# Output tiles in groups of four, and a step's matmuls in three groups with their own waits

### What does this kernel compute?

```python
def layer0(x, adapter_ids, W, b, A_all, B_all):
    A, Bw = A_all[adapter_ids], B_all[adapter_ids]
    h = jnp.einsum('bsd,brd->bsr', x, A)
    return jnp.einsum('bsd,od->bso', x, W) + b + jnp.einsum('bsr,bor->bso', h, Bw)

def layer1(x, adapter_mapping, W, b, As, Bs):
    A, Bm = As[adapter_mapping], Bs[adapter_mapping]
    h = jnp.einsum('bti,bir->btr', x, A)
    return jnp.einsum('bti,oi->bto', x, W) + b + 2.0 * jnp.einsum('btr,bro->bto', h, Bm)

x = x + layer0(x, ...)
x = x + layer1(x, ...)
```

### What was edited?

The order of a pass's 16 steps goes from pairs of output tiles (m0 h0, m1 h0, m0 h1, m1 h1, ...) to fours (m0 to m3 with h0, then m0 to m3 with h1, then m4 to m7 the same way), but for the first pass. Evictions, the adapter's extra matmuls, and the splits and loads for them, move to the steps that this allows, as do the sums and splits of the next pass's moving operands. A step waits for w_hi, does its four high x high matmuls, then the four high weights x low, then waits for w_lo and does the four with low weights. Waits for moving operands stand before the first use, of the high and the low part apart. The number of matmuls and all tile sizes stay.

```diff
@@ -31,9 +31,9 @@
 UP = {M3: (1, 0, +1), M4: (0, 1, +1), M7: (0, 2, -1), M6: (1, 2, +1)}
 
 
-UP_AFTER = {M3: (5, 6, 7, 9, 11, 12, 14, 15), M7: (2, 3, 6, 7, 10, 11, 14, 15)}
-B_SPLIT_AT = {M3: (2, 3, 6, 7, 9, 10, 12, 13), M7: (-1, 1, 4, 5, 8, 9, 12, 13)}
-B_LOAD_AT = {M3: (-2, -1, 3, 4, 7, 8, 10, 11), M7: (-3, -2, 1, 2, 5, 6, 9, 10)}
+UP_AFTER = {M3: (5, 6, 7, 8, 12, 13, 14, 15), M7: (4, 5, 6, 7, 12, 13, 14, 15)}
+B_SPLIT_AT = {M3: (2, 3, 6, 7, 10, 11, 13, 14), M7: (1, 2, 5, 6, 9, 10, 13, 14)}
+B_LOAD_AT = {M3: (-2, -1, 3, 4, 7, 8, 11, 12), M7: (-2, -1, 2, 3, 6, 7, 10, 11)}
 for late, early in ((M4, M3), (M6, M7)):
     for table in (UP_AFTER, B_SPLIT_AT, B_LOAD_AT):
         table[late] = table[early]
@@ -82,8 +82,18 @@
     GROUPS = KT // 4
 
 
-    ORDER = [(2 * mp + mm, h) for mp in range(MH // 2) for h in range(2) for mm in range(2)]
-    FREED = {h: max(j for j, (_, hh) in enumerate(ORDER) if hh == h) for h in range(2)}
+    PAIRS = [(2 * mp + mm, h) for mp in range(MH // 2) for h in range(2) for mm in range(2)]
+    FOURS = [(4 * mq + mm, h) for mq in range(MH // 4) for h in range(2) for mm in range(4)]
+
+    def order(q):
+
+        return PAIRS if q == 0 else FOURS
+
+    def freed(q, h):
+        return max(j for j, (_, hh) in enumerate(order(q)) if hh == h)
+
+    def finished(q, m):
+        return order(q).index((m, 1))
 
 
     N_UPD = [len(pr[5]) for pr in PRODUCTS]
@@ -106,13 +116,9 @@
     BIAS_AT = {blk: next((i, u) for i, u, s in t if s > 0) for blk, t in TOUCHES.items()}
 
 
-    EVICT = {}
-    for i in range(NPROD):
-        for m in range(MH):
-            at = 4 * (m // 2) + 3 + m % 2
-            if i in (M4, M3):
-                at = UP_AFTER[i][m] + 1
-            EVICT.setdefault((i, at % STEPS, at // STEPS), []).append(m)
+    def evict_at(q, m):
+
+        return 1 + (UP_AFTER[q % NPROD][m] if q % NPROD in (M4, M3) else finished(q, m))
 
     def evictions(g):
 
@@ -120,7 +126,7 @@
         out = []
         for late in (1, 0):
             if 0 <= q - late < NQ:
-                out += [(q - late, m) for m in EVICT.get(((q - late) % NPROD, j, late), [])]
+                out += [(q - late, m) for m in range(MH) if evict_at(q - late, m) == j + late * STEPS]
         return out
 
     UPS = [i for i in range(NPROD) if i in UP]
@@ -138,9 +144,9 @@
         return out
 
 
-    X_SUM_AT = (3, 5, 7, 9, 10, 14, 15, 15)
-    X_HI_AT = (4, 6, 14, 14, 15, 15, 16, 16)
-    X_LO_AT = (4, 6, 14, 14, 15, 15, 16, 16)
+    X_SUM_AT = (3, 4, 9, 10, 11, 13, 14, 15)
+    X_HI_AT = (4, 5, 12, 12, 13, 14, 16, 16)
+    X_LO_AT = (4, 5, 12, 12, 13, 14, 16, 16)
 
 
     X_SUM_FIRST = (10, 11, 12, 13, 14, 14, 15, 15)
@@ -457,7 +463,7 @@
         def slot_free_step(n):
 
             q, k = divmod(n, KH)
-            return q * STEPS + FREED[k // KS] + 1
+            return q * STEPS + freed(q, k // KS) + 1
 
         def f(ap):
             return ap.bitcast(fp32)
@@ -556,7 +562,7 @@
             def load_w(s):
                 q, j = divmod(s, STEPS)
                 pl, i = divmod(q, NPROD)
-                m, h = ORDER[j]
+                m, h = order(q)[j]
                 r = s % RAW
                 w_t = w_source(pl)
                 if q == M3:
@@ -1171,7 +1177,7 @@
                 if i in UP and pl >= PRE:
                     dve.wait_ge(up_done, b_unit(q, m) + 1)
                 else:
-                    dve.wait_ge(step_done, q * STEPS + ORDER.index((m, 1)) + 1)
+                    dve.wait_ge(step_done, q * STEPS + finished(q, m) + 1)
                 bank = shaped(pl, bank_of(q, m)[:, :])
 
                 if q == M5 and m == 0:
@@ -1420,6 +1426,8 @@
                                 pe.wait_ge(c_reduced, u // 2 * 2)
                             else:
                                 pe.wait_ge(h_lo_ready, u - PRE * 2)
+                    if k == KS:
+                        pe.wait_ge(x_lo_ready, (q + 1) * KH)
                     cols = a_split[:, k, :, :].rearrange("p c n -> p (c n)")
                     end = k == KH - 1 and which == 1
                     nc.tensor.matmul(h_acc[:, :], cols, xop_hi[:, n % XRING, :],
@@ -1459,7 +1467,7 @@
 
             for q in range(NQ):
                 pl, i = divmod(q, NPROD)
-                for j, (m, h) in enumerate(ORDER):
+                for j, (m, h) in enumerate(order(q)):
                     s = q * STEPS + j
                     bank = bank_of(q, m)
                     for n in range(NPART):
@@ -1467,7 +1475,7 @@
                             add_part_g(n)
 
                     turns = [(n, mm) for n in PARTS_AT.get(s, []) for mm in range(2)]
-                    pe.wait_ge(w_lo_ready, s + 1)
+                    pe.wait_ge(w_hi_ready, s + 1)
                     if h == 0:
 
                         if q == 0 and m < 2:
@@ -1483,21 +1491,27 @@
                         else:
                             qq, mm_ = divmod(q * MH + m - BANKS, MH)
                             pe.wait_ge(c_updated, evicted(qq, mm_))
-                    for kk in range(KS):
+                    first_use = j in (order(q).index((0, 0)), order(q).index((0, 1)))
+                    end = h == 1 and (i not in UP or pl < PRE)
+                    tiles = [(h * KS + kk, (q * KH + h * KS + kk) % XRING, kk) for kk in range(KS)]
+
+                    for k, place, kk in tiles:
                         if turns and kk in ((0, 2) if len(turns) == 2 else range(4)):
                             turn_part(*turns.pop(0))
-                        k = h * KS + kk
-                        n = q * KH + k
-                        if j in (0, 2):
-                            pe.wait_ge(x_lo_ready, n + 1)
-                        xh, xl = xop_hi[:, n % XRING, :], xop_lo[:, n % XRING, :]
-                        wh, wl = w_hi[:, s % RING, kk, :], w_lo[:, s % RING, kk, :]
-                        end = h == 1 and kk == KS - 1 and (i not in UP or pl < PRE)
-                        nc.tensor.matmul(bank[:, :], wh, xh, start=(k == 0), stop=False)
-                        nc.tensor.matmul(bank[:, :], wl, xh, start=False, stop=False)
-                        mm = nc.tensor.matmul(bank[:, :], wh, xl, start=False, stop=end)
-                        if kk == KS - 1:
-                            mm.then_inc(step_done, 1)
+                        if first_use:
+                            pe.wait_ge(x_hi_ready, q * KH + k + 1)
+                        nc.tensor.matmul(bank[:, :], w_hi[:, s % RING, kk, :], xop_hi[:, place, :],
+                                         start=(k == 0), stop=False)
+                    for k, place, kk in tiles:
+                        if first_use:
+                            pe.wait_ge(x_lo_ready, q * KH + k + 1)
+                        nc.tensor.matmul(bank[:, :], w_hi[:, s % RING, kk, :], xop_lo[:, place, :],
+                                         start=False, stop=False)
+                    pe.wait_ge(w_lo_ready, s + 1)
+                    for k, place, kk in tiles:
+                        mm = nc.tensor.matmul(bank[:, :], w_lo[:, s % RING, kk, :], xop_hi[:, place, :],
+                                              start=False, stop=end and kk == KS - 1)
+                    mm.then_inc(step_done, 1)
                     if s in B_AFTER:
                         pe.wait_ge(b0_loaded, BATCH * 16)
                         for n in range(2 * s, 2 * s + 2):
```

### What does the profiler show before the change?

The page is one execution under the profiler, slowest core; times in us unless marked ns, Lnnn a source line. Parts: engine busy times, 40 slices in busy tenths (PEclk is TensorE's granted clock), DMA queues, the critical chain, the costliest instruction groups (busy, mean ns, idle before and its releaser), DMA issues.

```text
span 2116.3 us, 27960 instructions
## 1 busy us (share of the span) xinstructions
PE 2070.0 (98%) x9388; PEld 1712.7 (81%) x9388; DVE 1587.9 (75%) x2181; ACT 732.7 (35%) x1295; POOL 714.6 (34%) x505
## 2 busy tenths in 40 slices
PE   6999999999999999999999999999999999999999
PEld 5988787878887878888887888887888887888887
DVE  5586678786879778668768687877676886777886
ACT  5572223322322333333333333333333333333332
POOL 2133305541313543122544041545140544221443
PEclk9999999999999999999999999999999999999999
DMA  9886647995737796646797555698564789564676
GB/s 296 278 302 213 200 132 232 270 312 154 238 112 218 229 301 196 208 147 185 220 299 248 172 183 156 200 281 293 149 222 126 210 259 306 161 219 118 220 215 196
DMA packets 285050, 459.08 MB, mean 217 GB/s; under 512 B 27628, under 2 KB 90092, under 8 KB 284396
## 3 DMA queue, kind: packets, MB, share of 16 engines
q1 hardware_dynamic: 216940, 334.59, 50.9%
q10 hardware_dynamic: 67968, 122.71, 19.1%
HBM read 383.80 MB, written 74.45 MB: 217 GB/s over the span
## 4 chain that ended last, share of the span: by engine, by line
PE 73%; DVE 10%; DMA 6%; issue 2%; SPq 2%; ACT 1%; POOL 1%; ACTq 0%; DVEq 0%; POOLq 0%
PE acc L1496 22%; PE acc L1498 22%; PE acc L1497 22%; DVE w_lo L1038 3%; PE h_acc L1429 2%; PE h_acc L1425 2%; DVE xop_lo L1064 2%; DMA b_raw<-pb_t 1%; DMA w_second<-v_t 1%; DMA w_raw<-wc_t 1%; DVE x_sum L1053 1%; PE acc L1439 1%; DVE c_pre L1217 1%; DVE c_acc L1147 1%; POOL w_raw L839 1%
## 5 line engine op out<-in xcount | busy, mean ns | idle before, releaser
L839 POOL TENSOR_TENSOR w_raw<-w_raw,w_second 128x512 f32<-128x512 f32 x464 | 661.0, 1427 | 1257.4 <-DMA w_second<-wc_t 657.1
L1496 PE MATMUL acc<-xop_hi,w_hi 128*128 128x512 f32 x2688 | 1059.2, 394 | 21.6 <-DVE w_lo L1038 21.5
L1498 PE MATMUL acc<-xop_lo,w_hi 128*128 128x512 f32 x2688 | 1050.0, 391 | 0.0
L1497 PE MATMUL acc<-xop_hi,w_lo 128*128 128x512 f32 x2688 | 1049.9, 391 | 0.0
L1038 DVE TENSOR_TENSOR w_lo<-w_raw,w_hi 128x512 fp32r<-128x512 f32 x672 | 589.7, 881 | 392.5 <-ACT w_hi L876 389.7
L876 ACT ACTIVATE w_hi<-w_raw 128x512 fp32r<-128x512 f32 x672 | 424.0, 631 | 1184.9 <-PE acc L1498 1024.2
L1496 PEld LDWEIGHTS acc<-xop_hi,w_hi 128*128 128x128 f32 x2688 | 506.7, 188 | 136.2 <-DVE w_lo L1038 33.1
L1498 PEld LDWEIGHTS acc<-xop_lo,w_hi 128*128 128x128 f32 x2688 | 506.7, 188 | 106.2
L1497 PEld LDWEIGHTS acc<-xop_hi,w_lo 128*128 128x128 f32 x2688 | 506.9, 189 | 101.6
L1064 DVE TENSOR_TENSOR xop_lo<-x_sum,xop_hi 128x512 fp32r<-128x512 f32 x240 | 156.2, 682 | 3.6 <-ACT xop_hi L889 3.0
L1217 DVE TENSOR_TENSOR c_out<-acc,c_out 128x512 f32<-128x512 f32 x224 | 150.4, 683 | 7.7 <-PE acc L1439 6.2
(11 more groups left out here) (99 smaller groups left out, 1014.5 us busy)
## 6 DMA issues: line engine op xcount, KB each, us to landing
w_raw<-wc_t SPq DMA_DIRECT2D x448, 256.0 KB, 3.8
w_second<-wc_t ACTq DMA_DIRECT2D x320, 256.0 KB, 4.5
w_raw<-v_t SPq DMA_DIRECT2D x208, 256.0 KB, 4.1
w_second<-v_t ACTq DMA_DIRECT2D x144, 256.0 KB, 4.7
x_in<-x_t SPq DMA_DIRECT2D x128, 256.0 KB, 6.4
out_t<-c_out SPq DMA_DIRECT2D x128, 256.0 KB, 5.4
w_part<-w_t SPq DMA_DIRECT2D x32, 512.0 KB, 7.2
x_pre<-w_t SPq DMA_DIRECT2D x64, 256.0 KB, 6.3
```

The costliest lines, as they stand in the source:

```text
L839: nc.gpsimd.tensor_tensor(w_raw[:, r, :], w_raw[:, r, :], w_second[:, n % RAW2, :], ALU.add if sign > 0 else ALU.subtract).then_inc(w_summ ...
L1496: nc.tensor.matmul(bank[:, :], wh, xh, start=(k == 0), stop=False)
L1497: nc.tensor.matmul(bank[:, :], wl, xh, start=False, stop=False)
L1498: mm = nc.tensor.matmul(bank[:, :], wh, xl, start=False, stop=end)
```

### What were the times without the change?

| | |
|---|---|
| time, median of 3 (lowest, highest) | 2113.07 us (2110.1, 2121.95) |
| span of the profiled execution | 2116.3 us |
| TensorE busy (share of the span) | 2070.0 us (98%) |
| VectorE busy | 1587.9 us (75%) |
| ScalarE busy | 732.7 us (35%) |
| GpSimd busy | 714.6 us (34%) |
| DMA | 459.08 MB, mean 217 GB/s |

### What did the forecast say?

The prediction took TensorE, busy for 98% of the span, as the bound; 16 us of w_lo waits and 3 us of clock won gave 2113 - 19 = 2094 us, range 2078 to 2114.

### Faster or slower?

Change in run time: -0.24%.

| | before | after |
|---|---|---|
| time, median of 21 (lowest, highest) | 2112.36 us (2101.86, 2121.95) | 2106.55 us (2102.43, 2112.78) |
| ratio of the times | | 0.9976, 95% interval 0.9965 to 0.9987 |
| span of the profiled execution | 2116.3 us | 2104.9 us |
| mean granted clock of TensorE | 0.996 | 1.000 |
| TensorE busy | 2070.0 us | 2063.8 us |

The kernel is 0.24% faster, 5.8 us by the medians; the forecast was 2094 us, 19 us less than before. The two profiled executions differ by more than the medians do: 11.4 us. The time of the one after was 2106.67 us for a span of 2104.9, so time is span plus about 1.8 us; by that the profiled execution of before took some 2118 us, 6 us more than its median.

A forecast was written before the change was run, and what follows sets the result against it.

The forecast's parts named there:

- No change in the pitch, the added waits cost nothing when they are already met: TensorE's matmul stream: three 128x512 matmuls still start every 0.68 us, and waits already met add nothing.
- 16 of the 21.5 us of waits for w_lo are won: TensorE's 19 waits for w_lo: some 2.5 us of slack per late tile wins 16 of 21.5 us.
- full DMA queues: Losses sit where queues are full: from 420 to 460 us, at 98% DMA share, TensorE lost 4.0 us.
- A late w_hi: In the full-queue stretches a late DMA holds up w_hi too, so the cluster of losses shrinks but does not vanish.
- The way to the slower side: Four open banks make VectorE's evictions late by about 0.8 us in each of 42 passes: about 2128 us; slower, chance 0.10.
- they free the operands sooner: Moving operands at a pass's end: first half freed two steps earlier, second wanted two later, spreading VectorE work; no size given.
- The clock: TensorE's granted clock, 0.96 in a full-queue stretch, costs some 7 us over the run; 3 us are taken back.

The follow-up runs named there:

- The fours alone: Kernel before with the changed tile order and tables, each k tile's three matmuls together and w_lo awaited at the start of a step: 2108.86 us, ratio 0.9980.
- the other mends: Transposes spread, q_half loads one step earlier, b_split made first; here on the changed kernel with sums in halves, but pairs and old tables: 2095.49 us, ratio 0.9916.

### Why was the prediction too large?

The forecast was 2094 us, 19 us less than before; 2106.55 us was measured, 5.8 us less (ratio 0.9976). The main cause of the measured outcome: TensorE no longer waits for the low weights w_lo (21.5 us in the profiled execution of before, none after), but 20.0 us of waits that were not there before took their place, for ScalarE's copies in the first pass (6.5 us), for evictions of banks (6.8), for the adapter's split weights (4.7) and for the bias sum (2.0). What the two profiled executions differ by beyond that is mostly the granted clock, which rose to 1.00 in the stretches of 40 us where stalls had brought it down to between 0.93 and 0.98.

Point by point:

- "No change in the pitch, the added waits cost nothing when they are already met" was right: 0.226 us per 128x512 matmul after, 0.227 before.
- "16 of the 21.5 us of waits for w_lo are won" is the step that failed. That the waits would go was right, even short of the mark; that time waited is time won was not. The low weights were late because VectorE was late, and VectorE stayed late (w_lo took 860 ns on average after, 881 before). It showed at the next thing TensorE needs of it: with the regrouped matmuls alone, in the old order of tiles, w_lo waits were 0.3 us and waits for the moving operands' low parts 11.5 us (ratio 0.9983); in the full change it was evictions, the adapter's split weights and the bias sum. Two parts of the 20.0 us have causes of their own: the 6.5 us in the first pass, and 3.1 us of the evictions; both are below.
- Why the weights come late I put down to full DMA queues. The runs show another cause: VectorE's operations with two SBUF inputs stand while GpSimd adds weight tiles (w_lo 881 ns on average, 693 at the median). With GpSimd's sums cut to 32 columns, the same DMA traffic and the old order, w_lo took 698 ns, its waits fell to 1.6 us, and the kernel 2083.3 us, ratio 0.9861. The changed order on top of that (0.9865) gained nothing more: on balance, all that the change does is to absorb this lateness. A late w_hi was not the main part: with the small sums and the way to w_hi made 0.6 us longer again the ratio was 0.9882. Nor was it the work that was left out: with whole sums, made in two instructions each in the kernel before, the time was 2101.2 us, ratio 0.9948, though the sums took longer.
- The crowding of the first pass was missed altogether, though it stands in the diff: the transposes of weight parts were tied to the loop over kk, and that loop now covers four matmuls and not twelve. It brought 12 waits of 0.44 to 0.65 us on ScalarE's copies; with the transposes spread again the kernel took 2103.5 us, ratio 0.9957, so this slip ate some 4 us, about 40% of what the rest of the change gains.
- The way to the slower side (four banks open at once, VectorE with 4 us of work in a step at a pass's end) was real but small: 6.8 us of waits for evictions in 5 places, all in the first two plans, and 4.7 us for the adapter's split weights, nearly all at the start of a pass in the last four plans, not 0.8 us in each of 42 passes. Two of the five, 1.57 us each, are the price of the shorter time for a bank: they stand at the same step in every trace with fours there, also where GpSimd's sums are cut short. The fours alone still gained (0.9980). That they free the operands sooner fits it, as no trace with fours in all plans has a wait for a moving operand and the regrouped matmuls in pairs have 10 to 12 us of them (3.5 us with the sums in halves and the other mends), but no run changes this alone.
- The 21.5 us were read from one execution, which by its span ran some 6 us above the kernel's median. A forecast from its waits starts from more than the usual run has to give.
- The clock: I took 3 us back, and it gave more. In the profiled execution after, no 40 us stretch between 100 and 2100 us is below 1.00, where five were before. By the shares lost there, 0.04 + 0.02 + 0.07 + 0.04 + 0.04 of 40 us, that is 8 us of the 11.4 between the two profiled executions (mean clock 0.996 and 1.000). It is only in part the luck of one execution: the mean granted clock was 0.9986 over the 21 executions of the kernel after, and 0.9957 over the 74 of the kernel before that were timed beside the experiments, by which I estimate 0.0029 x 2110 = 6 us. That is as much as the whole gain of the medians, so the idle time that was to be the main gain may have given next to nothing; how the 5.8 us divide between the two is not shown.

What stays open: whether the fours add anything to the groups beyond doubt (0.9957 against 0.9965 where the sums are whole; 0.9889 against 0.9916 where they are in halves), how the gain divides between idle time and clock, and what pairs with their own eviction steps would cost in the first two plans (with the evictions at the steps of the fours they cost 0.0037).

### What carries over to other kernels?

Ask why the awaited tile is late before counting the wait as gain: if its engine stays late, the wait moves to that engine's next product. Compare the mean of an operation with its median, and the forms of one line by where their inputs lie; a mean of 881 ns over a median of 693 pointed to the cause here, and splitting the other engine's instruction in two gained 11 us in the kernel before, twice what the reordering gave. When a loop is regrouped, look at everything that hangs on its counter.

### What did the runs show of the hardware?

- A VectorE subtraction of 128x512 fp32 with both inputs in SBUF took 0.69 us alone and up to 1.83 us beside GpSimd's 128x512 sum (1.30 us at the median); with one input in PSUM it never took over 0.70 us. The same sum cut from 512 to 2 x 256 and 4 x 128 columns brought the mean down from 850 to 785 and 751 ns, at 719, 886 and 1104 us of GpSimd's busy time. The longest subtraction fell with the piece: 1.83, 1.28 and 1.03 us beside pieces of 1.30, 0.74 to 0.92 and 0.46 us at the median (from 190 us on, where all such sums are cut), so one operation lost at most about one piece.
- The granted clock of TensorE (its levels are 1.2 and 2.4 GHz) averaged 0.93 from 220 to 260 us in the kernel before, which had stalled for 2.36 us at 218 and for 2.24 us at 228 us, and 1.00 in the kernel after in the same 40 us, whose longest stall there was 1.87 us. The length of a stall alone does not decide it: in the kernel before the clock averaged 0.96 from 420 to 460 us with a longest stall of 1.51 us, and 1.00 from 640 to 680 us with one of 2.17 us.
